# A decoder layer on eight cores: reciprocal root as two quadratic factors, and clips, folds and matmuls in another order

### Which function is being tuned?

```python
def _layernorm(x, axis=-1, eps=1e-05):
    m = jnp.mean(x, axis=axis, keepdims=True)
    v = jnp.var(x, axis=axis, keepdims=True)
    return (x - m) / jnp.sqrt(v + eps)
...
        def kan_linear(x, base_w, spline_w, spline_scaler):
            in_f = x.shape[-1]
            x2 = x.reshape(-1, in_f)
            base = jax.nn.silu(x2) @ base_w.T
            bases = b_splines(x2, make_grid(in_f))
            sw = spline_w * spline_scaler[..., None]
            spline = bases.reshape(x2.shape[0], -1) @ sw.reshape(sw.shape[0], -1).T
            return (base + spline).reshape(*x.shape[:-1], base_w.shape[0])
...
    x = x + _L0_attn_ref(_layernorm(x, axis=-1), L0_attn_qk_w, L0_attn_qk_b, L0_attn_v_w, L0_attn_cproj_w, L0_attn_resid_gain, L0_attn_skip_gain, L0_attn_centre_gain)
    x = x + _L0_xattn_ref(_layernorm(x, axis=-1), ctx_1024, ctx_1024, mask_SxS2_ff0, L0_xattn_qkv_base_w, L0_xattn_qkv_spline_w, L0_xattn_qkv_scaler, L0_xattn_out_base_w, L0_xattn_out_spline_w, L0_xattn_out_scaler)
    x = x + _L0_ffn_ref(_layernorm(x, axis=-1), L0_ffn_w_gate, L0_ffn_w_up, L0_ffn_w_down)
    return x
```

### What does the change do?

The reciprocal root of every norm becomes a polynomial of fourth degree in two quadratic factors; its two factors (steps 5 and 6) depend only on `w`, and its scale is folded into step 2. The fourth to tenth steps of the third norm's first tile go from GpSimd to VectorE, behind the last planes. The clips of the first tile of `x_kan` go from VectorE to ScalarE, as does one half of the folds of the first tile of `out_kan`. The products, two tanh operations, flips and warm-up matmuls take another order, and there are thirteen more warm-ups at the end of the cross-attention and of the output splines.

```diff
--- before.py
+++ after.py
@@ -34,8 +34,8 @@
 
 
 RSQRT_MAGIC = float(0x5F3759DF)
-CUBIC = 3.0 / 8.0
-RSQRT_SCALE = -0.5 * CUBIC**3
+LEFT, RIGHT = (-4.23703861939706, 5.2529648762340635), (-0.9024617486900262, 1.7026356208523814)
+QUARTIC_SCALE = 13.169772148132324
 
 PLANE_ORDER = [k + n for k in range(NB // 2) for n in (0, NB // 2)]
 STEPS = PLANE_ORDER[:NB // 2] + [NB] + PLANE_ORDER[NB // 2:]
@@ -190,41 +190,34 @@
                 self.out = event(name + "_out")
 
             def dve_step(self, dve, t, n):
-                self.a_step(dve, nc.vector, t, n)
-
-            def pool_steps(self, pool, t, steps):
-                for n in steps:
-                    self.a_step(pool, nc.gpsimd, t, n)
-
-            def a_step(self, eng, ops, t, n):
 
                 v = self.v[t]
                 stats, mean_var, mean, var = v[:, 0:6], v[:, 6:8], v[:, 6:7], v[:, 7:8]
-                v_eps, r0, w, cubic, r1, prod, r2 = (v[:, c:c + 1] for c in range(8, 15))
+                v_eps, r0, w, left, right, r1, r2 = (v[:, c:c + 1] for c in range(8, 15))
                 if n:
-                    eng.wait_ge(self.step[t], n)
+                    dve.wait_ge(self.step[t], {6: 5, 7: 6}.get(n, n))
                 if n == 0:
                     nc.vector.bn_stats(stats, x[:, t]).then_inc(self.step[t], 1)
                 elif n == 1:
                     nc.vector.bn_aggr(mean_var, stats).then_inc(self.step[t], 1)
                 elif n == 2:
-                    ops.tensor_scalar(v_eps, var, EPS, None, ALU.add).then_inc(self.step[t], 1)
+                    nc.vector.tensor_scalar(v_eps, var, EPS, QUARTIC_SCALE, ALU.add, ALU.mult).then_inc(self.step[t], 1)
                 elif n == 3:
-                    ops.tensor_scalar(r0.bitcast(I32), v_eps.bitcast(I32), -0.5, RSQRT_MAGIC, ALU.mult, ALU.add).then_inc(self.step[t], 1)
+                    nc.vector.tensor_scalar(r0.bitcast(I32), v_eps.bitcast(I32), -0.5, RSQRT_MAGIC, ALU.mult, ALU.add).then_inc(self.step[t], 1)
                 elif n == 4:
-                    ops.tensor_scalar(w, r0, v_eps, r0, ALU.mult, ALU.mult).then_inc(self.step[t], 1)
+                    nc.vector.tensor_scalar(w, r0, v_eps, r0, ALU.mult, ALU.mult).then_inc(self.step[t], 1)
                 elif n == 5:
-                    ops.tensor_scalar(cubic, w, 10.0 / 3.0, w, ALU.subtract, ALU.mult).then_inc(self.step[t], 1)
+                    nc.vector.tensor_scalar(left, w, LEFT[0], w, ALU.add, ALU.mult).then_inc(self.step[t], 1)
                 elif n == 6:
-                    ops.tensor_scalar(r1, cubic, 5.0, r0, ALU.add, ALU.mult).then_inc(self.step[t], 1)
+                    nc.vector.tensor_scalar(right, w, RIGHT[0], w, ALU.add, ALU.mult).then_inc(self.step[t], 1)
                 elif n == 7:
-                    ops.tensor_scalar(prod, r1, v_eps, r1, ALU.mult, ALU.mult).then_inc(self.step[t], 1)
+                    nc.vector.tensor_scalar(r1, left, LEFT[1], r0, ALU.add, ALU.mult).then_inc(self.step[t], 1)
                 elif n == 8:
-                    ops.tensor_scalar(r2, prod, 3.0 / CUBIC**2, r1, ALU.subtract, ALU.mult).then_inc(self.step[t], 1)
+                    nc.vector.tensor_scalar(r2, right, RIGHT[1], r1, ALU.add, ALU.mult).then_inc(self.step[t], 1)
                 else:
                     if t:
-                        await_(eng, self.normed, t - 1)
-                    ops.tensor_scalar(self.xn[t][:], x[:, t], mean, r2, ALU.subtract, ALU.mult).then_inc(self.normed.sem, 1)
+                        await_(dve, self.normed, t - 1)
+                    nc.vector.tensor_scalar(self.xn[t][:], x[:, t], mean, r2, ALU.subtract, ALU.mult).then_inc(self.normed.sem, 1)
 
             def dve_steps(self, dve, t, steps):
                 for n in steps:
@@ -241,7 +234,7 @@
 
             def act(self, act, t):
                 await_(act, self.turned, t)
-                nc.scalar.activation(self.xt[:, t], self.bank_of[t][:, 0:P], ACT.Copy, scale=RSQRT_SCALE).then_inc(self.out.sem, 1)
+                nc.scalar.activation(self.xt[:, t], self.bank_of[t][:, 0:P], ACT.Copy).then_inc(self.out.sem, 1)
 
 
         probs = [sb(f"probs{n}", [P, 512]) for n in range(6)]
@@ -476,7 +469,7 @@
         class Splines:
 
 
-            def __init__(self, name, source, ready, groups, squares, temps=None, planes=None, folds_by_dve=(), clips_by_dve=False, differences=False):
+            def __init__(self, name, source, ready, groups, squares, temps=None, planes=None, folds_by_dve=(), clips_by_dve=(), differences=False):
                 self.source, self.ready_in = source, ready
                 self.groups, self.per = groups, 4 // groups
                 self.squares = squares
@@ -577,7 +570,7 @@
             def dve_basis(self, dve, t, i):
                 far = self.far[t][:, self.part(i)]
                 basis, cube = self.squares(t, i)
-                wide, narrow = (cube, far) if self.clips_by_dve else (far, cube)
+                wide, narrow = (cube, far) if t in self.clips_by_dve else (far, cube)
                 await_(dve, self.cubed, t, 2 * i + 2)
                 if self.differences:
                     nc.vector.tensor_tensor(self.planes[t][:, 4 + 2 * i:6 + 2 * i], wide, narrow, ALU.subtract).then_inc(self.masked.sem, 2)
@@ -628,9 +621,9 @@
             return lambda t, i: (halves[i][:, 0], halves[i][:, 1])
 
         ctx_kan = Splines("ctx_kan", lambda t: ctx_t[:, t * P:(t + 1) * P], lambda t: (ld["ctx"], 16), 1, beside(banks[7], banks[7]))
-        x_kan = Splines("x_kan", lambda t: norm2.xt[:, t], lambda t: (norm2.out.sem, t + 1), 2, beside(banks[6], banks[3]), clips_by_dve=True)
+        x_kan = Splines("x_kan", lambda t: norm2.xt[:, t], lambda t: (norm2.out.sem, t + 1), 2, beside(banks[6], banks[3]), clips_by_dve=(1,))
         out_kan = Splines("out_kan", lambda t: cross.o_feat[:, t], lambda t: (cross.flipped_out.sem, t + 1), 2, beside(banks[5], banks[1]),
-                          temps=(ctx_kan.u, ctx_kan.far, ctx_kan.near), planes=ctx_kan.planes, folds_by_dve=((0, 0), (0, 1)), clips_by_dve=True,
+                          temps=(ctx_kan.u, ctx_kan.far, ctx_kan.near), planes=ctx_kan.planes, folds_by_dve=((0, 0),), clips_by_dve=(0, 1),
                           differences=True)
 
 
@@ -772,7 +765,6 @@
                 nc.gpsimd.tensor_scalar(ffn_w[:], ffn_i[:], float(np.float32(1.0 / 127.0)), None, ALU.mult).then_inc(ffn_ready, 1)
                 for t in range(NT):
                     out_kan.pool_silu(pool, t)
-                norm3.pool_steps(pool, 0, range(4, 10))
 
             @block.scalar
             def _(act):
@@ -858,21 +850,22 @@
                 act.wait_ge(ctx_kan.masked.sem, NB)
                 ctx_kan.act_square(act, 1, 0)
                 self_att.act_values(act, 1, 1)
+                for t in range(NT):
+                    ctx_kan.act_tanh(act, t)
                 self_att.act_flip_out(act, 1)
-                norm2.act(act, 0)
                 act.wait_ge(ctx_kan.masked.sem, NB + 4)
                 ctx_kan.act_square(act, 1, 1)
+                norm2.act(act, 0)
+                act.wait_ge(self_att.e_done, self_att.heads_upto(len(self_att.units)))
+                await_(act, norm2.out, 0)
                 for n in range(2):
                     x_kan.act_fold(act, 0, n)
                     x_kan.act_distance(act, 0, n)
-                act.wait_ge(self_att.e_done, self_att.heads_upto(len(self_att.units)))
-                await_(act, norm2.out, 0)
-                for n in range(2):
+                    x_kan.act_clip(act, 0, n)
                     x_kan.act_square(act, 0, n)
-                for t in range(NT):
-                    ctx_kan.act_tanh(act, t)
+                    if n == 0:
+                        norm2.act(act, 1)
                 x_kan.act_tanh(act, 0)
-                norm2.act(act, 1)
                 for n in range(2):
                     x_kan.act_fold(act, 1, n)
                     x_kan.act_distance(act, 1, n)
@@ -906,9 +899,11 @@
                 cross.act_flip_out(act, 0)
                 cross.act_exp(act, 15)
                 cross.act_out(act, 14)
+                out_kan.act_fold(act, 0, 1)
                 cross.act_out(act, 15)
                 out_kan.act_tanh(act, 0)
                 cross.act_values(act, 1, 0)
+                out_kan.act_distance(act, 0, 1)
                 act.wait_ge(cross.e_done, cross.heads_upto(len(cross.units)))
                 out_kan.act_square(act, 0, 0)
                 cross.act_values(act, 1, 1)
@@ -1073,17 +1068,16 @@
                 norm2.pe(pe, 1)
                 kan_qk(ctx_kan, 1, 1, range(5, 9))
                 kan_qk(x_kan, 0, 0, range(0, 4))
+                kan_values(ctx_kan, 1, 1, range(5, 9))
                 kan_qk(ctx_kan, 1, 0, [4])
                 kan_values(ctx_kan, 1, 0, [4])
                 kan_qk(ctx_kan, 1, 1, [4])
+                kan_values(ctx_kan, 1, 1, [4])
                 kan_qk(x_kan, 0, 0, range(4, 9))
```

(48 more changed lines are left out.)

### What does the profiler show before the change?

The page is one execution under the profiler, slowest core; times in us unless marked ns, Lnnn a source line. Parts: engine busy times, 40 slices in busy tenths (PEclk is TensorE's granted clock), DMA queues, the critical chain, the costliest instruction groups (busy, mean ns, idle before and its releaser), DMA issues.

```text
span 116.2 us, 2531 instructions; the slowest of 8 cores (111.9 to 116.2 us)
## 1 busy us (share of the span) xinstructions
PE 93.4 (80%) x858; PEld 73.0 (63%) x861; DVE 81.5 (70%) x282; ACT 62.4 (54%) x171; POOL 56.9 (49%) x80
## 2 busy tenths in 40 slices
PE   5857997879996995299998799998867479675791
PEld 2224745656875895299997687865646277554391
DVE  0823584849989879999492599786799965956120
ACT  5015996598994066395004095969497439502110
POOL 7121699999999999993000099920003002052000
PEclk9999999999999999959999999999999967999599
DMA  3889999999970000000000000000000000000001
GB/s 95 96 238 258 301 286 316 318 300 306 326 250 8 3 6 0 0 0 0 0 6 0 0 3 0 6 0 0 6 0 0 3 0 0 6 0 0 0 0 48
DMA packets 5437, 9.24 MB, mean 80 GB/s; under 512 B 432, under 2 KB 4528, under 8 KB 5424
## 3 DMA queue, kind: packets, MB, share of 16 engines
q1 hardware_dynamic: 5424, 9.08, 27.4%
HBM read 8.95 MB, written 0.13 MB: 78 GB/s over the span
## 4 chain that ended last, share of the span: by engine, by line
PE 30%; POOL 23%; DVE 19%; ACT 10%; DMA 8%; issue 5%; SPq 3%; POOLq 1%; DVEq 0%; ACTq 0%
POOL spl L733 12%; PE bank L973 11%; DMA spl<-in_spline 8%; POOL spl L742 7%; ACT probs L326 4%; PE bank L304 4%; PE bank L1011 3%; DVE bank L470 3%; PE bank L984 3%; PE bank L339 2%; ACT keys L362 2%; DVE x_kan_near L568 2%; DVE ctx_kan_far L574 1%; PE bank L177 1%; DVE bank L575 1%
## 5 line engine op out<-in xcount | busy, mean ns | idle before, releaser
L733 POOL TENSOR_TENSOR spl<-spl,scaler 128x384 f32<-128x384 f32 x24 | 23.6, 1004 | 3.2 <-DMA spl<-in_spline 3.2
L339 PE MATMUL bank<-first,probs 128*128 128x128 f32 x112 | 18.6, 286 | 2.2 <-ACT keys L362 1.4
L326 ACT ACTIVATE probs<-bank,cross_row_max 128x256 f32<-128x256 f32 x32 | 13.4, 492 | 8.5 <-DVE cross_row_max L470 8.5
L339 PEld LDWEIGHTS bank<-first,probs 128*128 128x128 f32 x112 | 12.4, 140 | 7.3 <-ACT keys L362 2.5
L356 DVE COPY keys<-bank 128x512 f32<-128x512 f32 x18 | 12.3, 689 | 3.8 <-PE bank L339 3.8
L470 DVE CUSTOM_DVE_ANT_0 bank<-bank,mask_q 128x256 f32<-128x256 f32 x32 | 12.5, 459 | 2.8 <-PE bank L304 2.8
L177 PE MATMUL bank<-idle_in 128*128 128x512 bf16 x32 | 12.7, 483 | 1.4 <-DVE idle_in L1177 1.2
L326 ACT ACTIVATE probs<-bank,self_row_max 128x128 f32<-128x128 f32 (+1 forms) x32 | 11.0, 451 | 0.9 <-DVE self_row_max L448 0.9
L541 POOL TENSOR_TENSOR ctx_kan_planes<-ctx_kan_planes,cross_o_feat 128x128 f32<-128x128 f32 x2 | 1.0, 516 | 20.6 <-ACT ctx_kan_planes L508 20.6
L1000 PE MATMUL bank<-kan_wo,ctx_kan_planes 128*128 128x128 f32 x36 | 8.1, 325 | 3.3 <-DVE ctx_kan_planes L583 3.1
L1000 PEld LDWEIGHTS bank<-kan_wo,ctx_kan_planes 128*128 128x128 f32 x36 | 7.5, 232 | 4.5 <-issue 3.8
(11 more groups left out here) (145 smaller groups left out, 207.0 us busy)
## 6 DMA issues: line engine op xcount, KB each, us to landing
spl<-in_spline SPq DMA_DIRECT2D x12, 384.0 KB, 12.0
out_w<-in_out_w SPq DMA_DIRECT2D x1, 640.0 KB, 13.1
base<-in_base SPq DMA_DIRECT2D x1, 576.0 KB, 12.2
rope_c<-in_rope SPq DMA_DIRECT2D x1, 576.0 KB, 12.9
ffn_i<-in_ffn SPq DMA_DIRECT2D x1, 576.0 KB, 13.9
scaler<-in_scaler SPq DMA_DIRECT2D x1, 384.0 KB, 7.7
uniform<-in_uniform SPq DMA_DIRECT2D x1, 256.0 KB, 9.6
mask_q<-in_mask_q SPq DMA_DIRECT2D x1, 256.0 KB, 12.1
```

The costliest lines, as they stand in the source:

```text
L326: nc.scalar.activation(probs[u % len(probs)][:, at], self.score_bank(u)[:, at], ACT.Exp, bias=self.row_max[t][:, h:h + 1], scale=self.sign ...
L339: last = nc.tensor.transpose(o[:, c:c + P], probs[u % len(probs)][:, (n * nk + kt) * P:(n * nk + kt + 1) * P], ident)
L733: nc.gpsimd.tensor_tensor(dst, spl[:, r, c], scaler[:, r], ALU.mult).then_inc(done, 1)
```

### How fast was the old version?

| | |
|---|---|
| median of 3 runs | 116.75 us (116.38 to 117.89) |
| profiled execution, its own time | 117.99 us |
| profiled execution, span of the slowest core (core 2) | 116.2 us |
| spans of the eight cores | 111.9 to 116.2 us |
| granted TensorE clock, core 2, mean | 0.956 |
| busy: PE / DVE / ACT / POOL | 93.4 / 81.5 / 62.4 / 56.9 us |

### Faster or slower?

The edit saved 5.9% of the run time.

The kernel after the change takes 110.28 us (median of 10 runs) against 117.77 us for the kernel before, timed beside it. The ratio is 0.9407, with a 95% interval of 0.9360 to 0.9454: 5.9% faster, about 7 us. The prediction was 112.0 us with a range of 110.0 to 114.3.

The account below looks back on a forecast made before the run. The prediction took two stretches to be bound by chains through VectorE, not by a busy engine. Its terms summed to 5.5 us, less 0.8 held back, so 4.7: 112.0 us, range 110.0 to 114.3.

Parts of the forecast that it names:

- Clips on ScalarE: Ahead of the second norm's second-tile transposition: with its clips on ScalarE it begins near 46.0 instead of 48.55, 2.5 us.
- The clock and the order behind it: Behind that wait: part of the 0.69 clock's loss returns, less about 0.4 for the last rotation's uncovered wait; 0.3 us net.
- The clock as a whole: Part of the loss at 0.69 clock behind the first wait returns; the half clock at 107.5 to 110.4 lifts, 0.6 us.
- The output stretch: Output splines: ScalarE takes half the folds, the flip stops queueing; ScalarE's second-tile fold comes 1.5 us earlier, 1.3 after delay.
- the flip's queue: Second tile's attention transposition no longer queues behind output products at 0.72 of the clock; counted within the output stretch's 1.3 us.
- The third norm on VectorE: Third normalisation runs on VectorE after the last planes, not on GpSimd, whose result released TensorE only at 105.44; 0.8 us.
- The warm-ups: Ahead of the third normalisation: they should lift the half clock of 107.5 to 110.4 us; 0.6 us.
- The polynomial: In the norms: as many steps as before, saving only a few overlapped latencies; no size given.
- The 0.8 us held back for chains that meet: Over the whole sum: chains that meet, and less throttled cores, should keep back 0.8 of 5.5 us.

### Why was the prediction right, and where its sum was too small?

The direction and the chains were right, and the time lies in the range: 110.28 us were measured where 112.0 had been forecast, in a range of 110.0 to 114.3. The gain was about 7 us instead of 4.7. That it lies in the range owes something to luck: the forecast started from 116.75 us for the kernel before, which took 117.77 us when timed beside the new one, and the measured ratio of 0.9407 times 116.75 gives 109.8 us, just outside. The terms one by one; a stage is a stretch between two events that both kernels have, and the flip is the transposition of the second tile's attention output, ahead of its output splines.

**The main cause.** The change takes waits out of two chains in which TensorE's list stood behind VectorE or behind its own unready products, and with the waits the drops of TensorE's clock go as well. With the middle stretch (the clips and the order around the second norm) alone put back as before, the changed kernel took 113.69 us: 3.4 us more. In the kernel before, the flip moved ahead of the output products saved 2.0 us by itself (ratio 0.9826, so 1.0 to 3.0 us). Filling the old waits with warm-up matmuls, without shortening any, kept TensorE at its full clock behind them on six of eight cores and took the kernel before from 117.64 to 114.79 us. So of the 7.3 us between the slowest cores about 3 are clock and about 4.5 are shorter waits.

**Clips on ScalarE: 2.5 us forecast, 2.56 measured.** From the self-attention's last flip to the transposition of the second norm's second tile the slowest core took 8.72 us before and 6.16 after. TensorE's idle time of 3.24 us there is gone. Three cores took only 5.4 us here and gave the difference back in the next stage; with that stage, 2.0 to 2.7 us arrive at full clock (23.3 us before, 20.7 to 21.3 after).

**The clock and the order behind it: 0.3 us net forecast, 0.83 measured.** Two effects hide in it. In the kernel before, cores that lost their clock after the wait took 15.98 us to the first cross scores, and cores that kept it 14.62: 1.36 us. The new order of products takes 15.15 at full clock on the slowest core, 0.53 more, and there TensorE stands idle for 0.54 us ahead of the last rotation (the rotary products of the second tile), close to the 0.4 that was forecast for this wait. It was the clock that was set too low: the forecast let the spline planes and GpSimd's SiLU swallow about half of it, and they did not, since a kernel with the old order and a full clock did the stretch in 14.50 us.

**The clock as a whole: 1.3 us forecast, 2.9 measured.** This is the term that was mis-sized most. The forecast counted 0.7 us behind the first wait and 0.6 ahead of the end. It had no term of its own for the output splines, where the clock of the slowest core was 0.84 over 15 us; a less throttled core of the same run did that stage in 1.12 us less.

**The output stretch: 1.3 us forecast, 1.9 measured at full clock, and the reason was ranked wrongly.** The forecast gave the folds moved from VectorE to ScalarE the first place and the flip's queue the second. The flip's input was ready at 92.29 us and the flip began at 94.50, since two unready output products and the slow matmuls behind them stood ahead of it; 2.21 us could be read directly from the trace. The flip moved alone brings the third norm's second transposition 1.1 us closer at the same clock and saves 2.0 us of the kernel's time, as most cores then keep their clock. The folds put back on VectorE lengthened the same two stages by 0.8 us and cost the changed kernel 0.6 us by the medians.

**The third norm on VectorE: 0.8 us forecast, about 0.5 measured.** It was never moved alone, but the stage from the flip to the third norm's second transposition gives it by differences at full clock. With the flip alone moved the stage took 14.5 us; with all of the change but the folds 13.74. Of these 0.8 us the polynomial holds 0.3 (13.4 us with the cubic and the Newton step again, 13.1 without) and the added warm-ups nothing (13.1 without them). In the kernel before, the norm's first tile released TensorE at 105.44 us, 2.8 us behind the last planes, and it now does so 2.3 us behind them (97.26 to 99.55).

**The warm-ups: 0.6 us forecast for them, nothing measured.** Without the thirteen added warm-ups the changed kernel took 110.19 us and the granted clock of its slowest core was 1.00 from the output splines to the end. The clock did rise there (0.84 to 1.00 in the stage of the output splines), but because the waits became shorter.

**The polynomial: next to nothing forecast, nothing measured in the time.** With the cubic and the Newton step again the kernel took 110.23 us. Two factors that overlap make a norm's chain 0.31 us shorter on VectorE, below what the times resolve.

**The 0.8 us held back for chains that meet were not lost.** The gains of one stage arrived in the next nearly whole: 2.7 us ahead at the first cross scores (64.53 to 61.84), 5.0 at the flip (94.50 to 89.54), 6.9 at the third norm's second transposition (109.52 to 102.62), 7.3 at the end. Reckoning a discount without naming the wait that takes it was the second error of the sum, beside the clock. Waits that take a gain back do exist here, but inside a stretch: 0.7 us of the flip's 1.8, and up to 0.8 of the clips' 3.3 on three cores.

### What carries over to other kernels?

Where the granted clock in the rows behind a wait is below full, price the wait twice: its own length, and the matmuls behind it at the difference between the two rates; cores of the same run that kept their clock give that price without an experiment (3.1 us here, against 2.9 for the kernel with the waits filled). In an engine's list, look for an instruction that was ready long before it began and see what stands ahead of it: one such line moved was worth more here (2.0 us) than moving a set of folds to another engine (0.6 us). Warm-up matmuls help where a wait must stay (2.9 us here), and do nothing once it is gone (110.19 us without them, 110.28 with).

### What did the runs show of the hardware that had not been expected?

**The same wait does not cost every core its clock.** Five cores of the kernel before waited 3.24 or 3.25 us ahead of the second norm's second transposition: core 1 kept a granted clock of 1.00 in the stage behind it, the other four lost theirs. Core 2 had 0.69 from 48.5 to 54 us, so much of that at the lower of the two levels, 1.2 GHz instead of 2.4. The other three cores waited 2.24 us; two kept the clock and core 7 lost it (0.89 in the stage behind). Core 1's transposition (timeline):

```profile
47.35 0.33 PE L240 MATMUL bank<-first,norm_xn 128*128 128x128 f32 x1 [3.24 <-DVE norm_xn L227]
```

The two levels, and that an idle engine goes to the lower, is what the Trainium skill states in "TensorE: Matmul & The Clock Gate", section "What's actually happening". The traces agree with the levels (0.50 on core 2 from 107.5 to 110.4 us, 1.00 on core 1 behind its wait) and show in addition that equal idle times end differently on different cores.

**Beside GpSimd's multiplications one kind of VectorE operation runs up to almost four times as long, and the others do not.** The near clip, a tensor_scalar of 128x256 f32, took 1.08 us in the kernel before while GpSimd multiplied spline weights (tensor_tensor, two inputs), and 0.29 us when it did not:

```profile
53.79 0.29 DVE L568 TENSOR_SCALAR x_kan_near<-x_kan_u 128x256 f32<-128x256 f32 x1
```

The norm's last step, a tensor_scalar as well, shows it from the other side. In the kernel before it ran after these multiplications, beside a GpSimd operation of one input (48.06 to 48.64 us), and took 0.34 us; in the kernel after it comes 2.5 us earlier and falls into the multiplications, and takes 0.96. The one before:

```profile
48.16 0.34 DVE L227 TENSOR_SCALAR norm_xn<-first,norm_v 128x128 f32<-128x128 f32 x1
```

So 0.6 us of what the moved clips gave were taken back, while ScalarE's clips took 0.5 us each at the same time. VectorE's other operations took as long beside the multiplications as without them: scalar_tensor_tensor of 128x256 0.42 us, and the norm's statistics 0.29 us:

```profile
41.54 0.29 DVE L207 BATCH_NORM_STATS2 norm_v<-first 128x6 f32<-128x128 f32 x1
```

The Trainium skill, "SBUF — State Buffer", section "SBUF: two separate sides", has some VectorE operations and GpSimd's share one pair of ports under an exclusive lock, while ScalarE never waits there. The traces agree: VectorE's tensor_scalar took 1.08 us there, and ScalarE's clips their 0.5 us.
